# First stage of a two-layer gated block: batch by batch, smoothing in halves, parts on GpSimd, and the first layer's expert results summed on TensorE

**Profile.** One profiled execution on the slowest core, in us unless ns is written; L12 is line 12 of the kernel. 1 busy time (PEld: TensorE's weight loads), 2 busy tenths in 40 slices (PEclk: granted clock), 3 DMA queues, 4 the chain that ended last, 5 costly groups with the idle time before them and its releaser, 6 DMA issues.

```text
span 355.5 us, 6101 instructions
## 1 busy us (share of the span) xinstructions
PE 301.4 (85%) x1572; PEld 237.6 (67%) x1577; DVE 238.3 (67%) x813; ACT 177.0 (50%) x532; POOL 110.2 (31%) x123
## 2 busy tenths in 40 slices
PE   2993857697999999999679707899999999999996
PEld 1782636476876777778447505478888877877874
DVE  4889669948462333444798378458888887767756
ACT  3666647473345455443226820157677557775310
POOL 1110030200235324445033000575554046665500
PEclk9997657999999999999989958699999999999999
DMA  8892000099312111111995200232222012222296
GB/s 249 257 417 107 0 0 2 1 376 378 131 52 75 56 46 44 61 62 69 326 442 213 90 0 0 60 106 84 80 81 70 0 47 89 90 89 76 89 354 237
DMA packets 15312, 44.51 MB, mean 125 GB/s; under 512 B 3120, under 2 KB 9520, under 8 KB 14640
## 3 DMA queue, kind: packets, MB, share of 16 engines
q1 hardware_dynamic: 9200, 30.67, 22.7%
q0 software_dynamic: 4608, 12.59, 11.2%
q10 hardware_dynamic: 1472, 0.87, 1.0%
HBM read 34.68 MB, written 9.44 MB: 124 GB/s over the span
## 4 chain that ended last, share of the span: by engine, by line
PE 68%; DVE 19%; DMA 5%; issue 3%; ACT 2%; SPq 1%; POOL 1%; DVEq 0%; ACTq 0%; POOLq 0%
PE bank L1254 54%; PE bank L1251 11%; DMA space<-results 3%; PE bank L1459 2%; DVE amq L766 2%; DMA space<-in_ctxt 2%; DVE stats L741 2%; DVE xr L1138 1%; DVE space L810 1%; DVE space L817 1%; DVE space L859 1%; SPq L422 1%; DVE topi L905 1%; DVE space L877 1%; DMA results<-space,result_i 1%
## 5 line engine op out<-in xcount | busy, mean ns | idle before, releaser
L1254 PE MATMUL bank<-space 128*128 (+5 forms) x666 | 163.7, 385 | 3.8 <-DVE space L963 1.7
L1254 PEld LDWEIGHTS bank<-space 128*128 128x128 f32 (+2 forms) x666 | 112.5, 185 | 28.3 <-issue 4.4
L466 POOL DMA_INDIRECT space<-ln_rows,token_i x48 | 45.8, 954 | 84.7 <-PE bank L1251 33.7
L1096 DVE SCALAR_TENSOR_TENSOR space<-space,keep,bank 128x256 f32 x86 | 41.3, 480 | 40.7 <-PE bank L1254 24.8
L1251 PE MATMUL bank<-cst,space 128*128 128x128 f32 (+1 forms) x285 | 55.5, 286 | 13.2 <-DMA space<-in_ctxt 7.1
L473 POOL DMA_INDIRECT results<-space,result_i x48 | 46.8, 975 | 55.0 <-DVE space L1096 54.4
L1251 PEld LDWEIGHTS bank<-cst,space 128*128 128x128 f32 (+1 forms) x285 | 38.3, 146 | 27.3 <-issue 11.1
L622 ACT ACTIVATE space<-space 128x128 f32<-128x128 f32 x71 | 22.1, 311 | 40.7 <-DVE space L1121 40.7
L1121 DVE TENSOR_SCALAR space<-bank 128x256 f32<-128x256 f32 x71 | 30.2, 425 | 13.1 <-PE bank L1254 10.4
L580 ACT COPY space<-space 128x256 f32 x86 | 35.6, 414 | 0.4 <-ACT space L574 0.3
L628 ACT COPY space<-bank 128x128 f32<-128x128 f32 (+1 forms) x86 | 24.8, 288 | 18.7 <-PE bank L1251 18.3
(11 more groups left out here) (195 smaller groups left out, 369.8 us busy)
## 6 DMA issues: line engine op xcount, KB each, us to landing
space<-in_w SPq DMA_DIRECT2D x1, 6528.0 KB, 20.1
space<-in_w SPq DMA_DIRECT2D x1, 6144.0 KB, 18.2
space<-results SPq DMA_DIRECT2D x8, 512.0 KB, 7.5
space<-in_gu SPq DMA_DIRECT2D x1, 3520.0 KB, 11.2
ln_rows<-ln SPq DMA_DIRECT2D x8, 256.0 KB, 11.4
space<-results SPq DMA_DIRECT2D x8, 256.0 KB, 4.7
space<-in_dn0a SPq DMA_DIRECT2D x1, 1408.0 KB, 14.2
xr<-in_x SPq DMA_DIRECT2D x4, 256.0 KB, 5.9
```

Of the source, the lines that this page charges most:

```text
L466: nc.gpsimd.indirect_dma_start(xg[:, j % RING, :], None, ln_rows[f], bass.IndirectOffsetOnAxis(ap=token_i[:, j:j + 1], axis=0)).then_inc(i ...
L1096: nc.vector.scalar_tensor_tensor(out_tile, out_tile, keep[:, s:s + 1], bank[6 + s % 2][:, 0:D], ALU.mult, ALU.add).then_inc(t_y[f], 1)
L1254: return nc.tensor.matmul(dst, lhsT, rhs, start=start, stop=stop)
```

**Old kernel.**

- median of 3 runs: 357.52 us (356.7 to 358.58)
- the profiled execution, and its span: 357.29 us, 355.5 us
- TensorE matmul, weight load: 301.4 us (85%), 237.6 us (67%)
- VectorE: 238.3 us (67%)
- ScalarE: 177.0 us (50%)
- GpSimd: 110.2 us (31%)
- chain that ended last: TensorE 68%, VectorE 19%, DMA 5%

**Reference program.**

```python
# x [4,256,256]; every linear here is float32 unless quantised
def smooth_quant_linear(x, w):              # once per batch, twice in a row
    s  = sqrt(max(amax_col(|x|), EPS) / max(amax_col(|w|), EPS))
    xs, ws = x / s, w * s
    x_scale, w_scale = amax_row(|xs|) / 127, amax_row(|ws|) / 127
    return round(xs / x_scale) @ round(ws / w_scale).T * x_scale * w_scale.T

def stage1(x, fside, ctx):                  # per batch, D = 256, C = 128
    h = smooth_quant_linear(layernorm(x), fside)
    gate, up = split(h, 2)
    return smooth_quant_linear(silu(gate) * up, ctx)

x += tanh(g_xattn[0]) * stage1(x, fside, ctx)
x += tanh(g_ffn[0])   * (routed(layernorm(x), 8 experts, top 2)  + shared(...))
x += tanh(g_xattn[1]) * (layernorm(x) @ softmax(q(ctx) @ k(ctx).T).T)
x += tanh(g_ffn[1])   * (routed(layernorm(x), 32 experts, top 4) + shared(...))
```

**Patch.** In the first stage the steps of different batches are interleaved. The scaling of the weights of batches 1 to 3 goes to GpSimd, in both linears, from a copy of the spread factors that ScalarE makes (`rowk`). The second linear's smoothing factors are computed in two halves, batches 0 and 1 and then batches 2 and 3. The adds of this stage's results to `xr` go to GpSimd. The gates are computed earlier, and the table of Silu is loaded. In the first expert layer all 16 routed results are summed on TensorE into the banks that hold the shared part, by diagonal matrices that ScalarE makes during the pairs, and VectorE adds one sum for each tile. `WARM` for the layer norm behind it goes from 12 to 1 for its first batch.

```diff
@@ -22,14 +22,16 @@
-BY_PE = [(t, j) for t in range(NT) for j in range(2 if t % 2 else 1, F1_CHOSEN)]
-FIRST_SCALED = 40
+BY_PE = [[(t, j) for t in range(NT) for j in range(2)],
+         [(t, j) for t in range(NT) for j in range(2 if t % 2 else 1, F1_CHOSEN)]]
+FIRST_SCALED = [18, 40]
-WARM = {1: (8, 4, 4, 2), 2: (12, 1, 1, 1), 3: (3, 3, 3, 0)}
+WARM = {1: (8, 4, 4, 2), 2: (1, 1, 1, 1), 3: (3, 3, 3, 0)}
 WARM_TILES = 10
+FIRST_HALF, SECOND_HALF = slice(0, B // 2), slice(B // 2, B)
...
+        def sum_of(f, t):
+            n, half = (t % 4, t // 4) if f else (t // 2, t % 2)
+            return bank[(0, 1, 6, 7)[n]][:, D * half:D * half + D]
+
+        def first_in_bank(f, t):
+            return t < 4 if f else t % 2 == 0
...
+        scaled_at = space[:, turns_at + (F0.packed + 1) * D:turns_at + packed_words]
+        scaled_at = [[scaled_at], [attT[:].rearrange("p b j s -> p (b j s)"), ln[:].rearrange("p t d -> p (t d)")]]
+        scaled = [[scaled_at[f][n // 16][:, P * (n % 16):P * (n % 16) + P] for n in range(len(BY_PE[f]))] for f in range(2)]
...
-            for b in range(B):
+            smooth_root(1, slice(0, B * DC))
+
+            def weight_products(rnd, b, width, src):
+                pool.wait_ge(rowk_kept, rnd * (B - 1) + b)
+                nc.gpsimd.tensor_tensor(xw[:, b, 2:4, 0:width], src, rowk[:, b:b + 1, 0:width].to_broadcast([P, 2, width]),
+                                        ALU.mult).then_inc(products_ready, 1)
+
+            def gated(b):
                 pool.wait_ge(qsilu, b + 1)
                 nc.gpsimd.tensor_tensor(aq[:, b, :, :], sg[:, b, :, :], hq[:, b, :, C:2 * C], ALU.mult).then_inc(a_ready, 1)
-            smooth_root(1, B)
-            norm_roots(1)
+
+            for b in range(1, B):
+                weight_products(0, b, D, fs[:, b, :, :])
+            gated(0)
+            gated(1)
+            gated(2)
+            smooth_root(2, FIRST_HALF)
+            gated(3)
+            weight_products(1, 1, C, cx[:, 1, :, :])
+            smooth_root(3, SECOND_HALF)
+            weight_products(1, 2, C, cx[:, 2, :, :])
+            weight_products(1, 3, C, cx[:, 3, :, :])
+
+            def add_quantised(b):
+                pool.wait_ge(yq_ready, b + 1)
+                for t in range(TPB):
+                    n = TPB * b + t
+                    nc.gpsimd.tensor_tensor(xr[:, n, :], xr[:, n, :], yq[:, b % 2, t, :], ALU.add).then_inc(x_done, 1)
+
+            add_quantised(0)
+            add_quantised(1)
+            add_quantised(2)
+            norm_root(1, 0)
+            add_quantised(3)
+            norm_root(1, 1)
+            norm_root(1, 2)
+            norm_root(1, 3)
             packed_rows(F0)
             norm_roots(2)
             norm_roots(3)
...
+            def keep_row(rnd, b, width):
+                act.wait_ge(rows_ready, rnd * B + b + 1)
+                at = S + C if rnd else D
+                nc.scalar.copy(rowk[:, b, 0:width], bank[4 * rnd + b][:, at:at + width]).then_inc(rowk_kept, 1)
+
...
+            def gate_silu(b):
                 act.wait_ge(dequant, TPB * (b + 1))
...
+            for b in range(1, B):
+                keep_row(0, b, D)
+            for b in range(B):
+                round_rows(0, b, D)
+                if b:
+                    keep_weight_scales(0, b - 1)
+            nc.scalar.preload_act_table(ACT.Silu)
+            keep_weight_scales(0, B - 1)
+            for b in range(B):
+                gate_silu(b)
+            keep_row(1, 1, C)
+            divide_attention(0)
+            divide_attention(1)
+            round_rows(1, 0, C)
+            keep_row(1, 2, C)
+            keep_row(1, 3, C)
+            round_rows(1, 1, C)
+            keep_weight_scales(1, 0)
+            round_rows(1, 2, C)
+            keep_weight_scales(1, 1)
+            divide_attention(2)
+            round_rows(1, 3, C)
+            keep_weight_scales(1, 2)
+            divide_attention(3)
+            keep_weight_scales(1, 3)
 
             for b in range(B):
                 act.wait_ge(attT_psum, b + 1)
...
-                    n = i - FIRST_SCALED
-                    if f and 0 <= n < len(BY_PE):
-                        t, j = BY_PE[n]
+                    n = i - FIRST_SCALED[f]
+                    if 0 <= n < len(BY_PE[f]):
+                        t, j = BY_PE[f][n]
                         if n == 0:
-                            act.wait_ge(probs_known, 1)
-                            act.wait_ge(ln_out[1], 16 * B)
-                        nc.scalar.activation(scaled[n], ident, ACT.Copy, scale=prob[:, j, t:t + 1]).then_inc(scaled_ready, 1)
+                            act.wait_ge(probs_known, f + 1)
+                            if f:
+                                act.wait_ge(ln_out[1], 16 * B)
+                        nc.scalar.activation(scaled[f][n], ident, ACT.Copy, scale=prob[:, j, t:t + 1]
...
+            def start_smooth(rnd, cols):
+                link(nc.vector.tensor_scalar(amc[:, :, cols], am[:, rnd, :, cols], Q_EPS, None, ALU.max))
+                link(nc.vector.reciprocal(ratio[:, 2, cols], amc[:, 1, cols]))
+                nc.vector.tensor_tensor(ratio[:, 0, cols], amc[:, 0, cols], ratio[:, 2, cols], ALU.mult).then_inc(ratio_ready, 1)
+
...
+            def find_maxima(rnd, b, width, products):
+                if b:
+                    dve.wait_ge(products_ready, rnd * (B - 1) + b)
+                dve.wait_ge(dve_chain, products)
+                last_max[rnd, b] = tick(col_max(amq[:, b, :], xw[:, b, :, 0:width]))
+
...
+            def dequantise(b):
+
+                dve.wait_ge(qmm_done, B + b + 1)
+                dve.wait_ge(wrow_kept, B + b + 1)
+                after(dve, x_done, TPB * (b - 1))
+                for t in range(TPB):
+                    ins = nc.vector.scalar_tensor_tensor(yq[:, b % 2, t, :], bank[b][:, D * t:D * t + D], qscg[:, b, t:t + 1],
+                                                         wrow[:, b, :], ALU.mult, ALU.mult)
+                ins.then_inc(yq_ready, 1)
+
...
+            def scale_batch(rnd, b, width, acts, weights=None):
+                products = scale_acts(rnd, b, width, acts)
+                if b == 0:
+                    products = scale_first_weights(rnd, width, weights)
                 else:
-                    add_quantised(0, first)
-
-            scale_rows(1, C, lambda b: aq[:, b, :, :], lambda b: cx[:, b, :, :], S, first_batch)
-            layer_norm(1, lambda b: b and add_quantised(b, dequantise(b)))
+                    row_scales(rnd, b - 1)
+                find_maxima(rnd, b, width, products)
+
+            scale_batch(0, 0, D, acts0(0), fs[:, 0, :, :])
+            scale_batch(0, 1, D, acts0(1))
+            scale_batch(0, 2, D, acts0(2))
+            quantise(0, 0, D)
+            scale_batch(0, 3, D, acts0(3))
+            quantise(0, 1, D)
+            keep_turned(0, 0, D)
+            row_scales(0, 3)
+            quantise(0, 2, D)
+            keep_turned(0, 1, D)
+            dequantise_hidden(0)
+            dve.wait_ge(expd, 2 * B)
+            nc.vector.reciprocal(erec[:], esum[:]).then_inc(erec_ready, 1)
+            dequantise_hidden(1)
+            quantise(0, 3, D)
+            keep_turned(0, 2, D)
+            hidden_max(0)
+            keep_turned(0, 3, D)
+            dequantise_hidden(2)
+            dve.wait_ge(dve_chain, hidden_max(1))
+            start_smooth(1, FIRST_HALF)
+            dequantise_hidden(3)
+            end_smooth(2, FIRST_HALF)
+            hidden_max(2)
+            scale_batch(1, 0, C, aq[:, 0, :, :], cx[:, 0, :, :])
+            dve.wait_ge(dve_chain, hidden_max(3))
+            start_smooth(1, SECOND_HALF)
+            scale_batch(1, 1, C, aq[:, 1, :, :])
+            end_smooth(3, SECOND_HALF)
+            quantise(1, 0, C)
+            scale_batch(1, 2, C, aq[:, 2, :, :])
+            quantise(1, 1, C)
+            keep_turned(1, 0, C)
+            scale_batch(1, 3, C, aq[:, 3, :, :])
+            quantise(1, 2, C)
+            keep_turned(1, 1, C)
+            row_scales(1, 3)
+            link(nc.vector.tensor_scalar(qscg[:], qsc[:, :, 0:TPB], gate[:, 0:1], None, ALU.mult))
+            dequantise(0)
+            quantise(1, 3, C)
+            keep_turned(1, 2, C)
+            dequantise(1)
+            keep_turned(1, 3, C)
+            layer_norm(1, lambda b: b + 2 < B and dequantise(b + 2))
 
...
+            def add_sums(F, t, g):
+
+                dve.wait_ge(sums_psum[F.f], t + 1)
+                after(dve, dve_chain, last_added.get(t, 0))
+                nc.vector.scalar_tensor_tensor(xr[:, t, :], sum_of(F.f, t), gate[:, g:g + 1], xr[:, t, :],
+                                               ALU.mult, ALU.add).then_inc(x_done, 1)
+
+            def add_results(b):
+                dve.wait_ge(sums_psum[0], TPB * (b + 1))
+                for t in range(TPB * b, TPB * b + TPB):
+                    add_sums(F0, t, 2)
 
...
+            def turn_hidden(b):
```

(156 more changed lines are left out.)

205 lines of the change are left out of this document (65 added, 140 removed).

**Effect.** Slower: a run takes 0.71% more time than it did.

| | before | after |
|---|---|---|
| median | 357.68 us (14 runs, 356.02 to 360.58) | 360.32 us (14 runs, 358.78 to 360.97) |
| ratio after / before | | 1.0071 (95% interval 1.0052 to 1.009) |
| span of the profiled execution | 355.5 us | 357.7 us |
| TensorE matmul | 301.4 us (85%) | 309.9 us (87%) |
| VectorE | 238.3 us (67%) | 230.3 us (64%) |

What follows compares the result with a forecast made beforehand. VectorE was taken to set the first stage's pace, and TensorE to bound the expert layer's pairs, which stay. 357.5 us less 3.2 (first stage) and 1.2 (sums) gave 353.1 us, between 350.0 and 356.5 us.

Steps and rivals of the forecast that it cites:

- Interleaving and halving fill VectorE's idle time: First stage: about 5.7 us of idle VectorE, around the first linear's quantisation and the wait for the second's factors, can be filled.
- That, and the moved work, brings the layer norm's last statistics 3.2 us earlier: First stage's end: with eight adds (3.3 us) and six weight products (3.7 us) off VectorE, last statistics about 3.2 us earlier.
- GpSimd's adds give back most of what VectorE saves: First stage's end: eight adds on GpSimd (5.8 us) stand in line with four square roots the layer norm awaits.
- The sums are worth 1.2 us: First expert layer's end: VectorE saves 3.3 us, TensorE's 16 summing matmuls take 6.2 us; about 1.2 us remain.
- The way to a slower kernel, about 359 us: GpSimd slows beside VectorE, its adds and roots become the layer norm's chain, sums hold TensorE longer; chance of slower 0.06.

**Why the prediction was wrong.**

I forecast 353.1 us, 350.0 to 356.5; the changed kernel takes 360.32 us where the kernel before takes 357.68 (ratio 1.0071). The main cause of the slowdown is the new first stage: with it alone the kernel took 362.31 us (ratio 1.0121), with the sums on TensorE alone 355.81 us (ratio 0.9953), and the two add up to what was measured.

The new first stage is longer in itself. From TensorE's first row of factors to the last multiplication of the second linear it takes 41.1 to 42.5 us in the five traces that have it, and 38.5 to 40.5 in the three with the old order. The fairest pair is two kernels in which matmuls without use held the granted clock at 1.00 from 42 to 73 us: the new order took 41.1 us and the old one 38.5, 2.6 us less. The second linear is what is long there, 17.1 us against 11.7.

The rest of the loss goes with the clock. Two stretches are bound by TensorE, and they take longer where part of them runs at half clock (1.2 GHz). From the first turn ahead of the first expert layer's routed pairs to the first load of the expert table, 24.5 to 24.7 us became 26.2 where the granted clock in 84 to 89 us was 0.66 in place of 1.00. From the last layer's table of pairs to the last load, 85.2 us became 86.7 where the clock at its start was 0.56 in place of 0.88. Together that is 3.2 us between the two traces compared. Two kernels with the new first stage, one with a few VectorE operations in another order and one with 27 matmuls without use in the second linear, had its last multiplication at 64.42 and 64.23 us, against 64.43 in the changed kernel. Both had a clock of 1.00 in 84 to 89 us, and they took 356.71 and 357.05 us, 3.6 and 3.3 us less than the changed kernel. It is not shown that the new order is what puts the low clock there: the kernel with the sums alone, which has the old first stage, had 0.66 and 0.59 in the same two stretches of its profiled execution, and the same 26.2 and 86.8 us.

- *Interleaving and halving fill VectorE's idle time.* Right up to the second linear's factors: they come 4.5 us earlier (46.77 in place of 51.30 us). Some of this is luck of the trace: the kernel before ran its first linear at a granted clock of 0.72 and the other seven traces have 0.81 there. At equal clock the gain from the first factors to the second is 2.8 us (24.0 in place of 26.8).
- *That, and the moved work, brings the layer norm's last statistics 3.2 us earlier.* This is the step that failed: they come 0.9 us later (72.60 in place of 71.67 us). From its first row of factors to its last multiplication the second linear takes 17.7 us (46.77 to 64.43), where it took 12.2 (51.30 to 63.52). The second half's factors need a chain of their own and come only at 52.35 us, 1 us later than all factors came before. From there each batch is a round trip: VectorE's scales, four roundings on ScalarE in 1.65 us, VectorE's quantisation; VectorE waits 2.9 us in three of them. I had followed VectorE's own durations and not ScalarE's. Giving VectorE other work in these waits left the end at 64.42 us; ScalarE, with row copies and the division of the attention between its roundings, then was busy 5.00 us of 5.00 (57 to 62 us). Full clock on TensorE left it at 64.23 us. How the 5.4 us divide between the second half's late factors and the round trips was not tested.
- *GpSimd's adds give back most of what VectorE saves.* They give back all of it: four adds and a root stand in the chain for 3.5 us, and from the last multiplication to the last turn of the layer norm it takes 12.4 us in both kernels, 63.52 to 75.96 and 64.43 to 76.88.
- *The sums are worth 1.2 us.* Right in sign, mis-sized low: the lag falls by 1.9 us over that layer, and the sums alone gave 0.5% (1.7 us). I had put 6.2 us for TensorE, as 16 matmuls of 386 ns. The trace has 32 matmul instructions of 379 ns that overlap, 7.07 us together, of which 6.06 stand in the chain; that 6.2 and 6.06 are close is luck.
- *The clock.* It was no term of my sum. I saw 0.72 and 0.63 in the stage that changed and did not ask where the low clock would fall next. The 3.2 us above are the larger part of the error behind the first stage.
- *The way to a slower kernel, about 359 us.* The time came out near it, but not in the way described. GpSimd's adds took 748 ns, close to the 728 of its products; the sums gained time; and the second linear was no part of it.

The Trainium skill, "TensorE: Matmul & The Clock Gate", section "What's actually happening", says that half rate is the default, that activity lifts it, and that the counting runs free of the kernel, so the same kernel can come out differently. The traces agree so far: with the order of a few VectorE operations changed and the turn ahead of the routed pairs at 83.97 us in place of 83.99, the clock behind it was 1.00 in place of 0.66.

What stays open is how the 1.2% of the new first stage (4.4 us) divides. Its own length is 1.2 us more in the traces of the kernel before and the changed one, 2.6 us at equal clock, and 3.5 us between the two kernels with all gaps filled. In the kernel with the new first stage alone, half of the loss was in the stage (2.4 us at its end) and half at the start of the last expert layer. With all gaps filled the changed kernel stood at 0.9969 and the old one at 1.0001 of the kernel before, but this is for both changes together: its first stage ended 3.8 us later, and the sums won back 2.9 us. Why the clock falls at 84 us in one kernel and at 78 in another was not settled either.

**What to carry to other kernels.**

Moving work off the busiest engine pays only if the round trip to the next engine is hidden too: follow the chain through all engines with their own durations. And where TensorE idles now and then, its half clock can fall into a stretch that TensorE bounds in one kernel and beside it in the next. Such a stretch took 26.2 us at a granted clock of 0.66 and 24.5 at 1.00, in the old order and in the new one. So a kernel tuned to a microsecond should be compared with the granted clock of each stretch beside its time, and at equal clock, before the order is blamed or praised.

**What the runs showed that I had not expected.**

Some small operations of VectorE end only when GpSimd ends the one it has in hand. In the timelines of the changed kernel (start, duration, engine) some of 2 or 4 elements a partition take 0.39 to 1.08 us, and their like take about 0.16:

```profile
25.52 3.72 POOL L498 TENSOR_TENSOR space<-space 128x512 f32<-128x512 f32 x3 [4.20 <-ACT space L582]
...
45.57 0.72 POOL L503 TENSOR_TENSOR space<-space 128x256 f32<-128x256 f32 x1 [0.54 <-ACT space L598]
```

```profile
26.96 1.08 DVE L899 TENSOR_SCALAR qsc<-amq 128x4 f32<-128x4 f32 x1
...
29.89 0.16 DVE L899 TENSOR_SCALAR qsc<-amq 128x4 f32<-128x4 f32 x1
...
45.73 0.58 DVE L872 TENSOR_TENSOR srs<-ratio 128x2 f32<-128x2 f32 x1
```

The 1.08 us end at 28.04, when the second of GpSimd's three products (1.24 us each from 25.52) ends too; the 0.58 us end at 46.31, with the product of 45.57. With the like at the smoothing's ratio (0.50 us) and at the layer norm's first product (0.62 us), four such waits cost VectorE about 2.1 us; three of them stand in the chain that ended last with 1.01, 0.59 and 0.62 us. All five traces of the new first stage have them. Not every small operation waits: a reciprocal of 2 elements at 43.56 us, beside a product of GpSimd from 43.52 to 44.24 us, took 0.17 us. That the shared time is the cause is read from the ends that coincide; no run changed it alone. The Trainium skill, "GPSIMD Engine Reference", section "Specifications", says that the two engines share interfaces to SBUF and contend when VectorE is in a two-port mode or has two inputs there. The trace agrees for the three waits of operations with two inputs (0.50, 0.58 and 0.62 us); whether the one of 1.08 us, with a single tensor as input, was in a two-port mode, no trace shows.
